# First ring loads and spill reload at a layer boundary: from one burst to one at a time behind attention's transposes

## The edit

Before, the six loads of ring units 48 to 50 wait only for products of the last group, and all four reload transfers are issued ahead of step 93's transpose. Now the second load of unit 48 waits until the transpose of step 91 has landed, those of unit 49 for steps 93 and 94, those of unit 50 for steps 96 and 97. The reload of block 0 stays ahead of the transpose of step 93, that of block 1 is issued behind it.

```diff
@@ sync_program @@
                             sy.wait_ge(s_prod0, prod(15, 3))
                             for s in s_spill:
                                 sy.wait_ge(s, 16 * 15)
+                        if hs in (94, 95):
+                            block = hs - 94
                             for part, (a, b) in enumerate(((0, 8), (8, 15))):
-                                for block in range(2):
-                                    sy.dma_start(rows0[block](a, b), h_d[block, :, 512 * a:512 * b].rearrange(
-                                        "p (k c) -> p k c", c=512)).then_inc(s_back[2 * block + part], 16)
+                                sy.dma_start(rows0[block](a, b), h_d[block, :, 512 * a:512 * b].rearrange(
+                                    "p (k c) -> p k c", c=512)).then_inc(s_back[2 * block + part], 16)
                         if 1 <= hs <= 128:
                             transpose_p(hs - 1)
@@ gpsimd_program, load_unit @@
                     elif i == 0:
                         g.wait_ge(s_prod0, prod(15, 1 if u == 50 else 0))
-                    if u >= 51 and 2 * u - 5 + i < 128:
-                        g.wait_ge(*pt_sem(2 * u - 5 + i))
+                    after = (None, 91, 93, 94, 96, 97)[2 * (u - 48) + i] if u < 51 else 2 * u - 5 + i
+                    if after is not None and after < 128:
+                        g.wait_ge(*pt_sem(after))
                     g.dma_start(cut(ring[k], i, 2048), fw[2 * u + i]).then_inc(s_hw[k], 16)
```

## The program it belongs to

```python
# layer norm, attention with keys/values from a stride-3 convolution, output projection, layer norm, residual
x = x + _layernorm(attn(_layernorm(x)))          # D = 1024, 16 heads of 64
def _ffn(x):                                     # D_HID = 4096, ternary weights
    h = silu(x @ w1.T * s1) * (x @ w2.T * s2)
    h = gelu(h @ h1.T * t1)
    h = gelu(h @ h2.T * t2)
    return h @ w3.T * s3
x = x + _layernorm(_ffn(_layernorm(x)))
```

## Where the time went without the edit

| what | value |
|---|---|
| time, median of 3 runs | 3008.35 us (3006.63 to 3078.99) |
| the profiled execution | 3008.88 us, span of its slowest core 3007.3 us |
| spans of the eight cores | 2972.3 to 3007.3 us |
| TensorE busy (matmul) | 2847.2 us, 95% of the span |
| VectorE, ScalarE, GpSimd busy | 40%, 35%, 11% |
| chain that ended last | PE 82%, DMA 5%, DVE 5%, ACT 4%, issue 3% |
| of it, DMA `ptb<-pb` | 2.9% |
| DMA `ring<-fw` | 80 issues of 512 KB, 6.6 us to landing (median) |

### Its profile

The page is one execution under the profiler, slowest core; times in us unless marked ns, Lnnn a source line. Parts: engine busy times, 40 slices in busy tenths (PEclk is TensorE's granted clock), DMA queues, the critical chain, the costliest instruction groups (busy, mean ns, idle before and its releaser), DMA issues.

```text
span 3007.3 us, 41732 instructions; the slowest of 8 cores (2972.3 to 3007.3 us)
## 1 busy us (share of the span) xinstructions
PE 2847.2 (95%) x15160; PEld 1327.4 (44%) x15160; DVE 1216.7 (40%) x1878; ACT 1053.8 (35%) x1650; POOL 335.2 (11%) x509
## 2 busy tenths in 40 slices
PE   5899878999999989799999999999999999999997
PEld 4665433444444434344444444444444444444443
DVE  6300664355666656422312211334444455444412
ACT  5413654665555445355524410321111111111102
POOL 0100111000011111000011210220000000000002
PEclk9999977999999999899999999999999999999998
DMA  7654677566778887766685656553444554554563
GB/s 196 148 91 106 126 152 141 90 103 112 118 123 145 136 116 122 153 105 111 99 153 122 135 105 118 133 121 64 84 84 85 90 90 78 87 91 86 97 134 98
DMA packets 303976, 341.88 MB, mean 114 GB/s; under 512 B 229088, under 2 KB 233152, under 8 KB 303776
## 3 DMA queue, kind: packets, MB, share of 16 engines
q0 software_dynamic: 63952, 229.93, 42.6%
q1 hardware_dynamic: 239824, 109.28, 18.1%
HBM read 453.18 MB, written 32.77 MB: 162 GB/s over the span
## 4 chain that ended last, share of the span: by engine, by line
PE 82%; DMA 5%; DVE 5%; ACT 4%; issue 3%; POOL 0%; DVEq 0%; POOLq 0%; ACTq 0%; SPq 0%
PE pf L1745 24%; PE pf L1679 15%; PE pf L1658 12%; PE pf L1694 10%; PE pf L1804 7%; PE pg L1439 4%; DMA ptb<-pb 3%; PE ps_b L1597 2%; DMA lx<-x_kv 2%; PE po_b L1616 1%; PE pf L1547 1%; PE pg L1454 1%; PE pf L1630 1%; ACT pb L1256 1%; DVE att L776 1%
## 5 line engine op out<-in xcount | busy, mean ns | idle before, releaser
L1745 PE MATMUL pf<-asum,wt 128*128 128x512 bf16 x2560 | 560.1, 380 | 6.5 <-DVE asum L995 3.8
L1679 PE MATMUL pf<-hsl,ring 128*128 128x512 bf16 x2048 | 450.5, 380 | 0.0
L1745 PEld LDWEIGHTS pf<-asum,wt 128*128 128x128 bf16 x2560 | 250.6, 98 | 310.8 <-issue 10.7
L1679 PEld LDWEIGHTS pf<-hsl,ring 128*128 128x128 bf16 x2048 | 197.9, 98 | 246.7 <-issue 13.6
L1694 PE MATMUL pf<-asum,wt 128*128 128x512 bf16 x1280 | 290.5, 383 | 2.1 <-DVE asum L899 2.1
L1658 PE MATMUL pf<-x2T,gw 128*128 128x512 bf16 x1024 | 230.6, 384 | 9.5 <-DVE hsl L879 8.2
L1013 DVE TENSOR_TENSOR wt<-wt,wt 128x2048 bf16<-128x2048 bf16 x160 | 195.0, 1220 | 105.6 <-DMA wt<-fw 56.5
L1658 PE MATMUL pf<-x2T,wt 128*128 128x512 bf16 x1024 | 221.2, 379 | 0.0
L879 DVE SCALAR_TENSOR_TENSOR hsl<-pf,scales,silu 128x512 bf16<-128x512 f32 x128 | 95.8, 749 | 264.8 <-ACT silu L1311 264.6
L1694 PEld LDWEIGHTS pf<-asum,wt 128*128 128x128 bf16 x1280 | 122.2, 98 | 161.8 <-issue 24.3
L1373 ACT ACTIVATE hsl<-pf,scales 128x512 bf16<-128x512 f32 x96 | 66.0, 687 | 362.8 <-DVE pf L1031 115.1
(11 more groups left out here) (188 smaller groups left out, 3040.3 us busy)
## 6 DMA issues: line engine op xcount, KB each, us to landing
wt<-fw POOLq DMA_DIRECT2D x240, 512.0 KB, 6.6
ring<-fw POOLq DMA_DIRECT2D x80, 512.0 KB, 6.6
lx<-x_kv SPq DMA_DIRECT2D x33, 512.0 KB, 4.7
gw<-fw POOLq DMA_DIRECT2D x32, 512.0 KB, 5.3
wcr<-wc_d POOLq DMA_DIRECT2D x8, 768.0 KB, 9.5
xresa<-x_own SPq DMA_DIRECT2D x8, 512.0 KB, 5.2
xp_d<-xresa POOLq DMA_DIRECT2D x8, 512.0 KB, 4.9
xresb<-x_own SPq DMA_DIRECT2D x8, 512.0 KB, 4.9
```

The costliest lines, as they stand in the source:

```text
L1679: ins = t.matmul(bank[:, :], cut(wu, k, 128), hsl[:, k * 1024 + th * 512:k * 1024 + th * 512 + 512], start=(n == 0), stop=(n == 31))
L1745: ins = t.matmul(bank[:, :], cut(w, k, 128), rhs, start=(first and k == 0), stop=(k == 15), skip_group_check=not first)
```

## Forecast, written ahead of the run

TensorE was taken to bound the kernel. Gains of 18 to 19 us less 2 us for later loads gave net 16 to 17 us, so 2992 us, 2986 to 3002 in 8 of 10 cases.

## Timing with the edit

The kernel now needs 0.59% less time.

| | before | after |
|---|---|---|
| median | 3014.62 us | 2998.07 us |
| ratio, 95% interval | | 0.9941 (0.9915 to 0.9967) |
| profiled execution, span of its slowest core | 3008.88, 3007.3 (core 6) | 3002.96, 3001.4 (core 0) |
| spans of the eight cores | 2972.3 to 3007.3 | 2956.7 to 3001.4 |
| step 91's transpose to landing, mean of 8 cores | 19.7 | 5.5 |

The ratio says about 18 us faster (10 to 26). It leaves out the runs in which four of the cores went at a lower clock (six of the 16 of the new kernel), while the two medians count them: the median of the other ten is 2987.8 us. They end 20.0 and 20.1 us earlier.

The account below looks back on a forecast made before the run.

Parts of the forecast that it names:

- The long wait: TensorE's 13.24 us wait for step 91's transpose: landing in about 8 us with one ring load in flight, some 12 us go.
- The cold clock: Behind TensorE's wait for step 91's transpose: 8 matmuls and two small attention groups at reduced pace, together some 3 us back.
- the first half's part: Plain layer's first half, 8.37 against 7.08 us: 1.5 us back, since its clock dips less.
- the second wait: TensorE's 3.69 us wait for step 93's transpose behind the whole reload: 2 us back with half the reload moved behind it.
- Later loads: Added cost at the plain layer: unit 50's second load, gated by step 97's transpose, fits by under 1 us; 2 us off.

## Afterwards

### Why the prediction was right, and where its terms were off

**The main cause.** A burst of six ring loads (weights for the plain second hidden layer, 512 KB each), issued within 5.3 us around the transpose of attention step 91, stretched that transpose from 5.5 to 19.7 us, and TensorE stood 13.1 us (mean of eight cores) for its result. Counted from the issue of that transpose, the plain layer began 12.9 us sooner with the loads spread and the spilled blocks still reloaded in the order of before; with the new reload order alone, 4.0 us sooner; with both, as in the change, 20.0 us sooner. The plain layer itself takes the same time in both kernels (503.0 and 502.9 us), since two small terms cancel: its first half no longer runs at a low clock (1.3 us), and ring loads now come late (1.2 us). So the 20 us reach the end of that stage, and the time falls by about 18 us (10 to 26) of 3014.62.

**The long wait goes.** The prediction expected 12 of the 13.24 us of TensorE's wait for step 91's transpose back, with the transpose landing in about 8 us. It lands in 5.5 us and the wait is gone on every core, 13.1 us in the mean. The size of the delay follows the loads in flight: none 3.5 us, one 5.5, two 8.8, four 13.8, six 19.7, so (19.7 - 3.5) / 6 = 2.7 us for each. Loads issued behind the transpose count too, as long as it has not landed: with the same four ahead and the two behind it taken away it landed in 13.8 in place of 19.7 us. The DMA traffic of core 6 before shows how it shared (queue: packets, MB, share of the 16 engines), from 1222 to 1236 us while the burst was under way, and from 1236 to 1240 us behind it:

```profile
q0 software_dynamic: 614, 2.25, 95.5%
q1 hardware_dynamic: 594, 0.15, 7.9%
```
```profile
q1 hardware_dynamic: 2030, 0.50, 63.8%
q0 software_dynamic: 44, 0.11, 14.3%
```

**The cold clock goes with the waits.** The prediction added 3 us behind the first wait and 1.5 us in the first half, from matmuls at half pace. Of the 20.0 us, 17.0 are waits (13.1 + 4.7 before, 0.7 after), and the other 3.0 are busy time at the low clock: before, the granted clock fell to 0.52 in the stretch with the wait, the lower of its two levels, and 8 matmuls took 3.58 us, now 1.90. The first half took 8.37 us on core 6 and takes 7.07 (8.5 and 7.2 in the mean of the cores). Here 4.3 us against 4.5 forecast: right, and so is the prediction's placing of the first half's part with the second wait. With the long wait alone gone the first half still took 8.4 us, with the second wait alone gone 7.2.

**The second wait.** The reload of the spilled blocks ahead of step 93's transpose made TensorE wait a second time, and the prediction expected 2 of 3.69 us back by moving half of it. This term was mis-sized twice: 3.69 us was core 6's, while the mean of the cores was 4.7 (up to 7.3); and only 0.7 us is left, so 4.0 came back. With all four reload transfers still ahead of step 93's transpose and the ring loads spread, the wait was even 6.6 us: TensorE, no longer held, gets there sooner, SyncE's queue is held by the reload for 6.67 us on core 6, and the transpose takes 10.3 us in place of 6.6. With the gates alone the stretch from step 91's transpose to the plain layer is 30.8 us, with the reload split as well 23.7: splitting the reload is worth 7.1 us on top of the gates, and 4.0 us without them.

**Later loads.** Two ring loads make a unit, the weights of two halves of the plain layer. The prediction took off 2 us for loads that now come late and named the third unit's second load, gated by step 97's transpose, as the tight one. The cost is 1.2 us (mean over the cores, 0 to 3.3), but the load is the one before: the second unit's second load, gated by step 94's transpose, which is issued behind the second half of the reload and takes 12.1 us on core 6. The third unit's loads cost something on one core only, 0.9 us. The place was wrong, the size near. With the first four loads sent at once, the plain layer took 501.5 us in place of 502.9, which puts the price of the gates there at 1.4 us.

**The sum.** Forecast were 12 + 3 + 2 + 1.5 - 2, 16 to 17 us; the trace has 13.1 + 3.0 + 4.0 + 1.3 - 1.2, about 20 us, most of the difference in the second wait. The ratio, about 18 us, cannot tell the two sums apart. As a time, 2992 us was forecast and the median is 2998.07 us, while the ten runs behind the ratio have 2987.8 us. So how near the forecast time came rests also on which runs are counted, and not on the mechanism. The profiled executions differ by 6 us only, which is no measure of the change: core 0, the slowest after, had lost time long before the boundary. The costliest line of the convolution (mean ns behind the comma), before on core 6 and after on core 0:

```profile
L1439 PE MATMUL pg<-xT,wcr 128*128 128x384 bf16 (+1 forms) x768 | 111.4, 308 | 0.0
```
```profile
L1441 PE MATMUL pg<-xT,wcr 128*128 128x384 bf16 (+1 forms) x768 | 134.7, 349 | 0.0
```

The same 768 matmuls took 23.3 us more at a granted clock of 0.81 against 1.00. The change does not touch them.

### What to carry to other kernels

When prefetch loads become free to go all at once, ask which small transfer on the critical path is in flight then: here a transpose that needs 3.5 us by itself cost 2.7 us more for each 512 KB load beside it. Gate each load on the landing of the small transfer, yet early enough for its own consumer (the gates here cost 1.2 us in late loads), and put only that part of a bulk reload ahead of it that is used first; moving the same burst by one transpose only moves the wait. To judge a change of 20 us where whole runs of one kernel differ by up to 29, measure one stretch between two fixed points on every core.

### What was not expected of the hardware

- Bandwidth was not shared by bytes: while transpose and ring loads were in flight together, one packet of 256 bytes moved for one of 4096 (594 against 614 in 14 us), and the transpose got 6% of the bytes.
- With a burst in flight, it is not only that transfers land late: with all six loads held back until step 91's transpose had landed, SyncE's queue needed 9.80 us to issue two reload transfers that took it 2.06 us in the change (core 6), and the transpose behind them was issued late. What held the queue was not tried.
- A burst issued by GpSimd 2 us behind a transpose did it no harm at all (3.4 us to landing): its first data moved 1.2 to 2.4 us after its first issue, over the cores.
